# Two transformer layers on eight cores: own PSUM banks for each half, and one explicit place for every unit of work

### Which function is being tuned?

```python
x = x + local_and_latent_attention(layernorm(x))   # 16 local heads of 8, 4 latent heads, gated mix
x = x + moe(layernorm(x))                          # 8 experts, top 2, gate/up 352, silu
x = x + state_space(layernorm(x))                  # Bu, diagonal recurrence, C
x = two_layers(layernorm(x))                       # the last part, DEPTH = 2, below

def _layer(x, wqkv, qs, ksc, wo, lg, lb, w1, b1, w2, b2):   # 8 heads of 64, WINDOW = 64
    h = shift_token(x)
    q, k, v = to_heads(split(h @ wqkv))
    q, k = rotary_xpos(l2norm(q) * qs, l2norm(k) * ksc)
    o = local_attention(q, k, v)          # a block of 64 sees itself and the block before it
    x = x + o @ wo
    h = layernorm(shift_token(x)) * lg + lb
    a, g = split(h @ w1 + b1)
    return x + (a * gelu(g)) @ w2 + b2
```

### What does the change do?

Every call of a stage's function gets its own place: tables such as PAIR_AT and UNIT_AT hold one number for each unit, and each engine adds its own offset, one for each j. The order on an engine follows from the sums. In the rear, half 0 of both layers uses banks 0 to 3 and half 1 banks 4 to 7, for all stages, and the waits that guarded shared banks go. The pairs of the first attention take three banks in turn for p < 22. The full-array matmuls after each quad's transposes (L904, called from `turned0`) are no longer issued. The sizes of the computing instructions stay as they are.

```diff
-        QK = 11
-        PAIRS = 44
-        POOLED = 48
-        TAIL = [90, 122]
-        MOE = [114, 167]
-        SSM = [173, 225]
-        PROJ = [197, 247, 269, 312]
-        WINDOWS = [227, 270, 291, 332]
-        FF = [246, 292, 313, 351]
-        STEPS = 411
-        def due(s, first, n=1):
-            i, odd = divmod(s - first, 2)
-            return range(i, i + 1) if not odd and 0 <= i < n else range(0)
+        PAIR_AT = [500, 535, 592, 646, 679, 682, 701, 724, 729, 740, 760, 764, 777, 811, 812, 827, 842, 850,
+                   869, 885, 912, 930, 946, 952, 977, 990, 1010, 1014, 1094, 1106, 1128, 1132]
+        QUAD_AT = [646, 682, 724, 740, 764, 811, 827, 850, 885, 930, 952, 990, 1014, 1106, 1132, 1223]
+        TAIL_AT = [924, 1357]
...
+        SSM_AT = [1787, 2356]
+        UNIT_AT = [
+            [2061, 2083, 2099, 2107],
+            [3777, 3789, 3791, 3808],
+            [3869, 3891, 3900, 3913],
+            [4710, 4735, 4743, 4778],
+        ]
+        WINDOW_AT = [
+            [2346, 2376, 2403, 2443],
+            [3888, 3905, 3918, 3941],
+            [4085, 4152, 4202, 4259],
+            [5341, 5395, 5454, 5496],
+        ]
+        FF_AT = [2976, 4184, 4674, 6358]
+        FIRST_STEP, END_STEP = -1591, 7067
+        def placed(s, at, lag):
+            return [i for i, step in enumerate(at) if step + lag == s]
+        def once(s, at, lag):
+            return range(at + lag == s)
+        def pair_bank(p):
+            return (4, 5, 3)[p % 3] if p < 22 else 4 + p % 2
+        def base_bank(j):
+            return 0 if j % NH else 4
         def score_bank(j, i):
-            return (i % 2) + (0 if j else 4)
+            return base_bank(j) + i % 2
         def turned_bank(j):
-            return 2 if j else 6
+            return base_bank(j) + 2
         def out_bank(j):
-            return 3 if j else 7
+            return base_bank(j) + 3
...
# TensorE, first attention
-                if p >= 2:
-                    pe.wait_ge(a_probs, p - 1)
+                if pair_done_for(p):
+                    pe.wait_ge(a_probs, pair_done_for(p))
...
-                full_array_work(7 if q < 2 else 3, 4 if q < 15 else 0)
+                full_array_work(7 if q < 2 else 0, 0)
...
# TensorE, feed-forward of the rear
-                for _ in due(s, FF[j]):
+                for _ in once(s, FF_AT[j], (-259, -108, -185, -268)[j]):
                     pe.wait_ge(d["ot"], at(j, "ot", WH))
-                    if j == 3:
-                        pe.wait_ge(x4_ready, 1)
-                    elif j:
-                        pe.wait_ge(d["y_in"], j + 2)
...
-                for _ in due(s, FF[j] + 10):
+                for _ in once(s, FF_AT[j], (44, 131, 144, -14)[j]):
                     pe.wait_ge(d["f_cols"], j + 1)
-                    if j == 1:
-                        pe.wait_ge(d["parts"], at(j + 1, "parts", UNITS))
...
-                for _ in due(s, FF[j] + 14):
+                for _ in once(s, FF_AT[j], (485, 243, 206, 708)[j]):
                     pe.wait_ge(d["mlp"], at(j, "mlp", 3))
...
# TensorE, projection of the rear
-                for _ in due(s, PROJ[j] - 2):
+                for _ in once(s, UNIT_AT[j][0], (-15, -93, -156, -154)[j]):
                     pe.wait_ge(d["y_in"], j + 1)
-                    if j:
-                        pe.wait_ge(d["qt_ready"], at(j, "qt_ready", 0))
-                    if j == 1:
-                        pe.wait_ge(d["ptw"], WH)
...
-                for i in due(s, PROJ[j], 2):
+                for i in placed(s, UNIT_AT[j][0:2], (-2, -18, -46, -7)[j]):
...
-                for u in due(s, PROJ[j], UNITS):
+                for u in placed(s, UNIT_AT[j], (-4, -13, -15, -30)[j]):
...
-                for u in due(s, PROJ[j] + 12, UNITS):
+                for u in placed(s, UNIT_AT[j], (95, 88, 86, 129)[j]):
...
# VectorE, feed-forward and projection of the rear
-                for _ in due(s, FF[j] + 6):
+                for _ in once(s, FF_AT[j], (195, 28, 47, 207)[j]):
                     normalise_rear(2, h, ...)
...
-                for _ in due(s, FF[j] + 16):
+                for _ in once(s, FF_AT[j], (398, 266, 308, 521)[j]):
                     dve.wait_ge(d["w2"], j + 1)
...
-                for u in due(s, PROJ[j] + 10, UNITS):
+                for u in placed(s, UNIT_AT[j], (67, -26, 86, 107)[j]):
                     normed(j, u)
-                for u in due(s, PROJ[j] + 2, UNITS):
+                for u in placed(s, UNIT_AT[j], (5, -302, 3, -21)[j]):
                     parts(j, u)
```

More of the change, by code:

```diff
@@ L340, in at @@
             return j * PER_PART[name] + n
-        NORM0 = 0
-        QK = 11
-        PAIRS = 44
-        POOLED = 48
-        TAIL = [90, 122]
-        MOE = [114, 167]
-        SSM = [173, 225]
-        PROJ = [197, 247, 269, 312]
-        WINDOWS = [227, 270, 291, 332]
-        FF = [246, 292, 313, 351]
-        STEPS = 411
-        def due(s, first, n=1):
-            i, odd = divmod(s - first, 2)
-            return range(i, i + 1) if not odd and 0 <= i < n else range(0)
-        def quads_due(s, first):
-            q, rest = divmod(s - first, 4)
-            return range(q, q + 1) if not rest and 0 <= q < N_QUADS else range(0)
+        START_AT, PAIRS_AT, POOLED_AT = -1463, 458, 607
@@ L405, in wait_loaded, with run_steps @@
             eng.wait_ge(loaded[g], 16 * sum(v == g for v in group.values()))
[L407 to L415, removed]
+        def run_steps(step):
+            for s in range(FIRST_STEP, END_STEP):
                 step(s)
@@ L478, in weights_of_block @@
             def weights_of_block(q):
+                if q == 0:
+                    wait_loaded(pool, "attention")
                 pool.wait_ge(a_pt, q + 1)
@@ L522, in front @@
             def front(s):
-                for _ in due(s, NORM0):
+                for _ in once(s, START_AT, 145):
                     inverse_deviation(0, NT)
@@ L545, in front @@
                                     gr[:].unsqueeze(1).to_broadcast([P, NT * NH0, HD0]), ALU.mult).then_inc(gate_ready, 1)
-                for _ in due(s, PAIRS + 30):
+                for _ in once(s, PAIRS_AT, 448):
+                    wait_loaded(pool, "attention")
                     pool.wait_ge(x_loaded, 16)
@@ L561, in front @@
                                         ALU.mult).then_inc(m_hid, 1)
-                for i in due(s, SSM[0] - 10, 4):
+                for i in placed(s, [SSM_AT[0] + 16 * i for i in range(4)], -176):
                     if i == 0:
@@ L661, in local_exp @@
                 for a in range(2):
-                    last = A.activation(prob[:, q % 2, first + a], ps[:, 4 + p % 2, a * 2 * P + P:(a + 1) * 2 * P], ACT.Exp,
+                    last = A.activation(prob[:, q % 2, first + a], ps[:, pair_bank(p), a * 2 * P + P:(a + 1) * 2 * P], ACT.Exp,
                                         bias=maxes[:, p % 4, a:a + 1])
@@ L827, in rear @@
                 for h in range(NH):
-                    for _ in due(s, SSM[h] + 5):
+                    for _ in once(s, SSM_AT[h], (66, 93)[h]):
                         act.wait_ge(s_made, h + 1)
@@ L934, in tail @@
                 b = 4 * h
-                for _ in due(s, TAIL[h] - 2):
+                for _ in once(s, TAIL_AT[h], (2, -53)[h]):
                     pe.wait_ge(a_out, TT * (h + 1))
@@ L944, in tail @@
                     last.then_inc(a_back, 1)
-                for _ in due(s, TAIL[h] + 10):
+                for _ in once(s, TAIL_AT[h], (96, 90)[h]):
                     pe.wait_ge(mixed_ready, h + 1)
@@ L950, in tail @@
                     last.then_inc(mixed_made, 1)
-                for _ in due(s, TAIL[h] + 14):
+                for _ in once(s, TAIL_AT[h], (124, 105)[h]):
                     pe.wait_ge(mixed_t, h + 1)
@@ L958, in tail @@
                     last.then_inc(a_proj, 1)
-                for _ in due(s, TAIL[h] + 22):
+                for _ in once(s, TAIL_AT[h], (177, 294)[h]):
                     pe.wait_ge(xn_ready[1 + h], 1)
@@ L967, in experts @@
                 xt_h = xt[:, h * TH:(h + 1) * TH]
-                for _ in due(s, MOE[h]):
+                for _ in once(s, CHUNK_AT[h][0], (-21, -52)[h]):
+                    if h == 0:
+                        wait_loaded(pe, "experts")
                     pe.wait_ge(xt_ready[1 + h], 1)
@@ L979, in experts @@
                     last.then_inc(m_logits, 1)
-                for c in due(s, MOE[h], NCH):
+                for c in placed(s, CHUNK_AT[h], (-2, -4)[h]):
                     lo, n = E_CHUNKS[c % 3]
@@ L1010, in front @@
                     turn_tiles(xn, 3).then_inc(xt_made[0], 1)
-                for u in due(s, QK - 2, 8):
+                for u in placed(s, COLUMN_AT[0:8], -127):
                     if u == 0:
@@ L1018, in front @@
                     T.matmul(ps[:, u % 3, :], wqk[:, u, :], xt[:], start=True, stop=True).then_inc(qk_made, 1)
-                for _ in due(s, QK + 21):
```

(59 more changed lines are left out.)

248 lines of the change are left out of this document (128 added, 120 removed), and 4 rows, old and new, of the table CHUNK_AT.

### What did one profiled run look like?

How to read it: one execution, slowest core, us unless ns; L and a number is a source line. 1 busy time by engine, 2 the same in 40 slices (tenths; PEclk the granted TensorE clock), 3 DMA queues, 4 the chain that set the end, 5 groups by cost and what they waited for, 6 DMA issues and landing times. The chain is left out here.

```text
span 360.8 us, 5314 instructions; the slowest of 8 cores (355.2 to 360.8 us)
## 1 busy us (share of the span) xinstructions
PE 287.2 (80%) x1745; PEld 200.8 (56%) x1745; DVE 209.4 (58%) x599; ACT 156.7 (43%) x437; POOL 150.2 (42%) x241
## 2 busy tenths in 40 slices
PE   6889888998798897899887885857689697286645
PEld 2334445665487785687566761624368574165533
DVE  2583553558668545645997449917873425982231
ACT  1434143555444442336424832644542844165423
POOL 2895650953524548844443514202420600511320
PEclk9695568899999999899959997678658679679978
DMA  5389940000000000000100002001000001100000
GB/s 117 53 259 329 315 109 1 2 2 0 2 0 4 0 2 1 0 2 0 30 0 3 0 2 58 1 0 32 0 1 2 0 3 32 27 0 16 3 0 15
DMA packets 10700, 12.81 MB, mean 36 GB/s; under 512 B 4464, under 2 KB 8624, under 8 KB 10288
## 3 DMA queue, kind: packets, MB, share of 16 engines
q1 hardware_dynamic: 10672, 12.47, 12.2%
HBM read 10.63 MB, written 0.26 MB: 30 GB/s over the span
## 5 line engine op out<-in xcount | busy, mean ns | idle before, releaser
L560 POOL TENSOR_TENSOR low<-low,wqk 128x256 f32<-128x256 f32 (+1 forms) x48 | 35.2, 736 | 42.6 <-DVE low L1499 38.8
L706 ACT ACTIVATE low<-ps 128x256 f32<-128x256 f32 (+1 forms) x48 | 18.3, 382 | 48.3 <-PE ps L988 43.9
L1000 PEld LDWEIGHTS ps<-down_w,low 128*128 128x128 f32 (+1 forms) x192 | 30.1, 202 | 9.4 <-POOL low L560 6.4
L987 PE MATMUL ps<-xt,gate_w 128*128 128x256 f32 (+1 forms) x96 | 31.5, 411 | 4.7 <-DVE low L1499 4.7
L1000 PE MATMUL ps<-down_w,low 128*128 128x128 f32 (+1 forms) x192 | 31.8, 291 | 3.8 <-POOL low L560 3.7
L483 POOL TENSOR_TENSOR rings<-rings,key_before 128x512 f32<-128x512 f32 x16 | 20.2, 1268 | 31.9 <-ACT rings L671 31.8
L1499 DVE SCALAR_TENSOR_TENSOR low<-low,ps 128x256 f32<-128x256 f32 (+1 forms) x48 | 19.9, 416 | 22.1 <-ACT wqk L707 21.9
L589 POOL TENSOR_TENSOR qr<-rope_a,rope_b 128x512 f32<-128x512 f32 x16 | 20.2, 1266 | 29.9 <-DVE ss L1686 29.9
L662 ACT ACTIVATE rings<-ps,maxes 128x128 f32<-128x128 f32 x64 | 19.9, 365 | 25.2 <-DVE maxes L1379 25.1
L988 PE MATMUL ps<-xt,up_w 128*128 128x256 f32 (+1 forms) x96 | 30.5, 401 | 0.0
L596 POOL TENSOR_TENSOR rings<-rings,wmax 128x512 f32<-128x512 f32 x16 | 16.7, 1051 | 30.8 <-DVE wmax L1719 30.8
(11 more groups left out here) (256 smaller groups left out, 663.9 us busy)
## 6 DMA issues: line engine op xcount, KB each, us to landing
down_w<-in_down_w SPq DMA_DIRECT2D x1, 1536.0 KB, 19.1
wqkv<-in_wqkv SPq DMA_DIRECT2D x2, 768.0 KB, 16.8
vte<-vt SPq DMA_DIRECT2D x12, 128.0 KB, 2.3
gate_w<-in_gate_w SPq DMA_DIRECT2D x1, 1408.0 KB, 12.9
up_w<-in_up_w SPq DMA_DIRECT2D x1, 1408.0 KB, 16.6
w<-in_w SPq DMA_DIRECT2D x2, 341.0 KB, 11.5
wqk<-in_wqk SPq DMA_DIRECT2D x1, 512.0 KB, 4.2
wo<-in_wo SPq DMA_DIRECT2D x2, 256.0 KB, 16.3
```

The source lines that it names most:

```text
L560: G.tensor_tensor(hid[0:n, k % 2, :], sil[0:n, k % 2, :], up[0:n, k % 2, :], ALU.mult).then_inc(m_hid, 1)
L987: T.matmul(ps[0:n, k % 2, 0:TH], gate_w[:, lo:lo + n], xt_h, start=True, stop=True)
L1000: last = T.matmul(ps[:, 2 + ge % 2, i * P:(i + 1) * P], hid[0:n, k % 2, i * P:(i + 1) * P], down_w[0:n, c, :], start=(c % 3 == 0 and i == ...
```

### How fast was the old version?

| | |
|---|---|
| time, median of 3 runs | 363.21 us (361.95 to 369.03) |
| the profiled execution: time / span of the slowest core | 362.6 us / 360.8 us |
| spans of the 8 cores | 355.2 to 360.8 us |
| PE (TensorE) busy | 287.2 us, 80% |
| DVE (VectorE) busy | 209.4 us, 58% |
| ACT (ScalarE) busy | 156.7 us, 43% |
| POOL (GpSimd) busy | 150.2 us, 42% |
| mean granted TensorE clock, slowest core | 0.844 |

### What did the forecast say?

Bounds: the first attention's pairs, going round three engines through two PSUM banks, and the rear's chains of short dependent steps. Terms 7 + 4 + 5 = 16 us off 363.2 gave 347 us, range 336 to 360 us.

### What happened to the run time?

The kernel now needs 5.6% less time.

The kernel after takes 343.70 us (median of 4 runs, 341.69 to 344.77), the kernel before 362.69 us on the same chip (4 runs). The ratio is 0.9435, 95% interval 0.9302 to 0.9567: faster, by some 19 us.

The account below looks back on a forecast made before the run.

Parts of the forecast that it names:

- First attention: Pairs of the first attention: fillers go and a third bank comes, winning half of VectorE's wait for scores, 7 us.
- the experts only shift: Experts, between the first attention and the rear: they only shift in time; no gain booked.
- Feed-forward of j = 0: Rear: its chain takes 16.4 us alone instead of 27.1 among the projection of j = 1; 4 us booked.
- the part given back: Rear, second half: VectorE must do the units of j = 1 and j = 2 together, so 4 of 10.7 us booked.
- Feed-forward of j = 2: Rear: normalising ahead of most rotation units ends TensorE's 5.17 us wait and frees turned units held 6.5 us; 5 booked.
- The end: Last windows and feed-forward: a chain that no bank shortens; no gain booked.
- The way to the other side: Late projection of j = 1 adds 10.7 us, lower clock eats 7; ends at 369 us; slower by over 2%: 0.07.

### Why was the prediction right in its time and wrong in most of its reasons?

The main cause of the gain is the order, the places of the units in the engines' queues, and not the third bank and not the missing fillers (the full-array matmuls after each quad's transposes). Of two kernels that both have two banks for the attention's pairs and no fillers, the one in the old order took 366.94 us and the one in the new order 348.06 us, both beside runs of the kernel before of 362.48 us: 18.9 us. They differ also in the rear's banks and in two banks of the latent attention. The old order with the rear's new banks alone ran at 1.0011 (0.9976 to 1.0045) of the kernel before, so those banks win nothing by themselves; how much of the new order they make possible is open, as the new order was not run with the old ones. The third bank for the pairs adds 4.4 us by the medians. The fillers' removal won nothing: in the old order it cost 1.2%, in the new one it made no difference. The prediction was 347 us, by 7 us in the attention, 4 around the feed-forward of j = 0 and 5 around that of j = 2. 343.70 us were measured, within its range; the parts were these:

- *First attention, 7 us booked, 10.0 measured at the first expert matmul.* The step was that the fillers and the missing third bank held the pairs' scores back. For the bank it holds: in the new order the pairs take 68.9 us with two banks and 63.4 with three. For the fillers it is wrong. Taken out of the kernel before, they made it 1.2% slower, the pairs took 71.5 instead of 66.7 us, and TensorE stood at its half clock of 1.2 GHz from 50 to 75 us while it was busy for 23.1 of these 25 us. Forty of them put back into the kernel after changed nothing (0.9459 of the kernel before, against 0.9435). A row that shows filler work in the same queue as a late producer doesn't say that the filler delays it. By the Trainium skill, page "TensorE: Matmul & The Clock Gate", section "What's actually happening", TensorE is throttled by default and activity lifts the throttle. The trace agrees: with the fillers the granted clock from 50 to 70 us was 0.82, without them 0.50 from 50 to 75.
- *The border to the experts, not in the prediction at all.* The prediction had the experts only shift, and so missed 6.4 of the 10.0 us, and 4.4 us more between the first expert matmul and the rear's first output projection. From the last pair's scores to the first expert matmul it took 7.4 us before and 1.0 us after. The experts of the first half need the residual and normalised tokens of that half, not the last pairs; the new order puts that chain of 6 to 7 us four pairs earlier. With the last pairs moved ahead of it again, the first expert matmul came at 102.6 instead of 88.4 us and the kernel took 0.9742 of the kernel before's time. Between the first expert matmul and that output projection TensorE's work is the same (96.9 us busy before, 96.1 after, on the slowest cores) and its idle time among it is less; 3.3 of the 4.4 us lie in the experts themselves. Which place did that wasn't tried.
- *Feed-forward of j = 0, 4 us booked, 0.4 us lost.* The step was that this feed-forward, freed of the projection of j = 1, gains 10.7 us, of which the second half gives back a part. The mechanism was right; the term that was mis-sized is the part given back, put at 6.7 us and measured at 11.0. The feed-forward alone took 16.5 us, 10.6 less than before, and the stretch behind it grew from 35.9 to 46.9 us, since the projection of j = 1 had been done in its shadow. VectorE has the same 41.1 us of work in the 63 us of both kernels; of the second stretch it is busy for 36.6 of 46.9 us now, for 21.6 of 35.9 before. So 15.0 us of work moved and only 4.0 us of it fell into idle time there. What else bounds that stretch was not tested.
- *Feed-forward of j = 2, 5 us booked, 2.8 measured.* The step was that the normalising moves ahead of most rotation units, so that TensorE no longer waits for it and its two big feed-forward groups no longer hold the turned units back. The size was off and the mechanism too. The wait of 5.17 us is gone in the kernel after, but the two groups still stand ahead of the first turned unit, and from the normalised transposes to that unit it is 299.77 - 291.15 = 8.6 us instead of 6.5. The normalising stands ahead of two of the four rotation units, and of one before. In the kernel before, the normalising alone moved forward, by two units, brought the first turned unit 22.6 us behind the transposes of j = 3 instead of 22.8, and the kernel to 1.0109 of its time. The two traces show something else. VectorE's first rotation unit waited 3.38 us for ScalarE, because TensorE and ScalarE did the value projection first:

```profile
301.52 0.69 DVE L1676 TENSOR_TENSOR rope_a<-ps,rope_c 128x512 f32<-128x512 f32 x1 [3.38 <-ACT room L769]
...
303.39 0.41 DVE L1741 TENSOR_TENSOR down_w<-y,ps 128x256 f32<-128x256 f32 x1
```

```profile
282.84 0.42 DVE L1760 TENSOR_TENSOR down_w<-y,ps 128x256 f32<-128x256 f32 x1 [1.37 <-PE ps L1216]
...
285.65 0.69 DVE L1695 TENSOR_TENSOR rope_a<-ps,rope_c 128x512 f32<-128x512 f32 x1 [0.71 <-ACT room L797]
```

  Upper fence before, lower fence after: now the query's projection comes first, and the residual and the moments of j = 2 fill VectorE's wait. From the transposes to the end of the last rotation unit it is 14.6 instead of 19.0 us. Part of that is lost again behind it, where ScalarE copies the turned units one at a time. This is read, not tested alone.
- *The stretch from the output projection of j = 1, not forecast, 2.8 us.* It has almost the same work on every engine. Its clock was 0.77 on the slowest core before and 1.00 after, and cores of the kernel before that had the full clock took 19.8 us against 19.3 now. So 2.3 of the 2.8 us are clock. The clock seems to come with the order: in the four kernels traced in the new order all 32 cores had the full clock there, in the four in the old order 16 of 32. The kernel after spends 31 to 34 us of the rear at the half clock, the kernel before 44 to 62.
- *The end, forecast unchanged, 1.3 us.* No bank shortens this chain. On the slowest cores the wait for the last normalising is 3.23 instead of 3.88 us; where the rest comes from was not looked into.

The way to the other side that the prediction named, a clock that falls in the first attention and a projection of j = 1 that is late by the whole feed-forward, was half there. The kernel after spends 54 us at 1.2 GHz before the first expert matmul and the kernel before 27 (medians of the cores), and the late projection took back all that the feed-forward of j = 0 had won. Gains that the prediction didn't have outweighed both. That the time came out near the forecast is in good part luck. Of the 16 us booked, the three places named brought 10.0 - 6.4 = 3.6, -0.4 and 2.8 us, together 6.0; the border to the experts brought 6.4 and the stretches forecast unchanged 8.5 (4.4 + 2.8 + 1.3).

### What carries over to other kernels?

With in-order queues on every engine, look at each border between stages for the chain that feeds the next stage, and place it as early as its inputs allow; what the old stage still has to do fits between. More banks help only where the order lets a second unit use them: here a third one gave 4.4 us in a tight round trip, and new ones in the rear gave none under the old order. Before filler work on TensorE is counted as a cost, ask whether the engine had anything else to do, and what the clock of the real work becomes without it.

### What did the runs show of the hardware?

VectorE's normalising of two 128x128 tiles took 2.55 us at 96.73 us in the kernel before and 0.60 us at 88.19 us in the kernel after. In the first case GpSimd ran two masking operations beside it, which read both inputs from SBUF; in the second it was idle:

```profile
96.67 2.53 POOL L483 TENSOR_TENSOR rings<-rings,key_before 128x512 f32<-128x512 f32 x2
```

VectorE's pair ended at 99.28 us and GpSimd's at 99.20. The Trainium skill, page "SBUF — State Buffer", section "Who interferes with whom", says that GpSimd's ports are VectorE's second pair, and that when VectorE runs in a mode that uses both pairs, whoever issues first keeps the shared one for the whole instruction and the other waits. The trace agrees: GpSimd began first, at 96.67 us, and VectorE took 1.3 us for a tile instead of 0.3. In which mode VectorE ran the trace doesn't show. So an order can also be slower because two operations that are on different engines come to lie side by side.

GpSimd's queue let two operations of 0.2 and 0.7 us, whose input was there at 86.3 us, stand until 95.72 us behind two masking operations whose inputs were late (the kernel after with its last four pairs moved ahead of the experts). By the Trainium skill, "PSUM — Partial Sum Buffer", section "Engine vs sequencer instructions", the queues of these engines are strictly first in, first out; the trace agrees.
